# The start of a two-layer kernel on one core: placement of sixteen partial sums, the weight split, the first products and the additions

## What was changed

The sums of the sequences 0 and 1 go to the upper half of bank PB, those of 2 to 13 to the three banks of PT, and those of 14 and 15 to the lower half of PB, after the first addition has read it. None is in PS, so the gate products of chunk 0 don't wait for additions; those of chunk 1 (PT) wait for the fourth. VectorE makes five additions in place of four: of 2, 4, 4, 4 and 2 sequences (the first three before the recurrence, the last two behind steps 0 and 1). GpSimd takes one power of 128 x 8 for each quarter where it took two of 128 x 4, and begins to split the weights when VectorE has the row terms. The first chunk's six products with the high part are issued ahead of the three with the low part.

```diff
--- before.py
+++ after.py
@@ -249,6 +249,11 @@
 
         RSZ = [VP[:, T * 32:(T + 1) * 32] for T in range(TILES)]
         RSM = [VP[:, 32 * t:32 * t + 65 * (B - 1) + 1:65] for t in range(2)]
+        def value_sums(b, n):
+            at = (b + 2) // 4 - 1
+            bank = PT[:, at * 512:(at + 1) * 512] if 0 <= at < 3 else PB
+            return bank[:, (b + 2) % 4 * 128:((b + 2) % 4 + n) * 128]
+
         CST = [COLS[:, n * B:(n + 1) * B] for n in range(3)]
         XV = X[:, :].rearrange("p (t d) -> p t d", d=D)
 
@@ -406,9 +411,9 @@
                 pool.wait_ge(a_var, q + 1)
                 g.tensor_scalar(RS[:, cols], MV[:, TILES:][:, cols], EPS, None, ALU.add).then_inc(a_rs, 1)
                 pool.wait_ge(a_rs, q + 1)
-                for t in range(2):
-                    g.tensor_tensor(RSM[t][:, 4 * q:4 * q + 4], RS[:, cols][:, t::2], EPST[:, 0:4], ALU.pow
-                                    ).then_inc(a_rstd, 1)
+                rsz = VP[:, 260 * q:260 * q + 260].rearrange("p (b c) -> p b c", c=65)[:, :, 0:64:32]
+                g.tensor_tensor(rsz, RS[:, cols].rearrange("p (b t) -> p b t", t=2),
+                                EPST[:, 0:QUARTER].rearrange("p (b t) -> p b t", t=2), ALU.pow).then_inc(a_rstd, 1)
 
             def rstd_scan(c):
                 pool.wait_ge(b_var, c + 1)
@@ -430,6 +435,7 @@
             for q in range(4):
                 rstd_quarter(q)
             pool.wait_ge(ld_w, 16)
+            pool.wait_ge(a_rows, 3)
             g.tensor_copy(WH[:, :], W[:, 0:SPLIT * 128]).then_inc(small_split, 1)
             pool.wait_ge(small_split, 1)
             g.tensor_tensor(WL[:, :], W[:, 0:SPLIT * 128], WH[:, :], ALU.subtract).then_inc(small_split, 1)
@@ -861,7 +867,7 @@
             for T in range(TILES):
 
                 if T % QUARTER == 0:
-                    pe.wait_ge(a_rstd, 2 * (T // QUARTER) + 2)
+                    pe.wait_ge(a_rstd, T // QUARTER + 1)
                 j = T % 4
                 ins = mm(PA[32 * j:32 * j + 32, 0:128], RSZ[T], X[:, T * D:(T + 1) * D], start=(T < 4),
                          stop=(T >= TILES - 4), tile_position=(0, 32 * j), skip_group_check=True)
@@ -875,14 +881,6 @@
             pe.wait_ge(a_cp, 2)
             mm(PA[:, 0:B], w(WV0), CST[1], start=True, stop=True).then_inc(a_mm, 1)
             pe.wait_ge(a_cp, 3)
-            for b in range(B):
-
-                bank = PS[:, b // 4 * 512:b // 4 * 512 + 512] if b < 12 else PT[:, 0:512]
-                ins = mm(bank[:, b % 4 * 128:b % 4 * 128 + 128], CST[2][:, b:b + 1].broadcast_to([P, P]), w(WO0),
-                         start=True, stop=True)
-                if b % 4 == 3:
-                    ins.then_inc(a_mm, 1)
-
             def turn_scan(c):
                 pe.wait_ge(norm, 4 * c + 4)
                 if not begins(c):
@@ -895,9 +893,20 @@
 
             def inputs_part(p, par):
                 pe.wait_ge(lo, p + 1)
+                pe.wait_ge(x1_done, 4)
                 cols = ncols(p, CHUNK)
                 for k, n in ((2, WC), (1, WI), (0, WF)):
                     three(GATE[par][k], wh(n), wl(n), YHI[:, cols], YLO[:, cols], start=True)
+
+            def first_inputs():
+                cols = slice(0, CHUNK)
+                pe.wait_ge(hi, 1)
+                for k, n in ((2, WC), (1, WI), (0, WF)):
+                    mm(GATE[0][k], wh(n), YHI[:, cols], start=True, stop=False, skip_group_check=True)
+                    mm(GATE[0][k], wl(n), YHI[:, cols], start=False, stop=False, skip_group_check=True)
+                pe.wait_ge(lo, 1)
+                for k, n in ((2, WC), (1, WI), (0, WF)):
+                    mm(GATE[0][k], wh(n), YLO[:, cols], start=False, stop=False, skip_group_check=True)
 
             def cell_part(t, par, half):
                 pe.wait_ge(cell, 3 * t + 1)
@@ -913,11 +922,16 @@
                 if more:
                     inputs_part(p + 1, 1 - par)
 
+            for b in range(B):
+
+                if b == 14:
+                    pe.wait_ge(x1_done, 1)
+                ins = mm(value_sums(b, 1), CST[2][:, b:b + 1].broadcast_to([P, P]), w(WO0), start=True, stop=True)
+                if b % 4 == 1 or b == B - 1:
+                    ins.then_inc(a_mm, 1)
             turn_scan(0)
             pe.wait_ge(small_split, 2)
-            pe.wait_ge(x1_done, 3)
-            inputs_part(0, 0)
-            pe.wait_ge(x1_done, 4)
+            first_inputs()
             with pe.Fori(0, CHUNKS // 2 - 1) as k:
                 scan_pair(2 * k, 0)
                 scan_pair(2 * k + 1, 1)
@@ -1347,31 +1361,36 @@
                 cols = slice(q * QUARTER, (q + 1) * QUARTER)
                 mean_variance(v, ch.did, ch.settle, BN[:, q * QUARTER * 6:(q + 1) * QUARTER * 6], MV[:, cols],
                               MV[:, TILES:][:, cols], NMR[:, cols]).then_inc(a_var, 1)
-            dve.wait_ge(a_rstd, 8)
+            dve.wait_ge(a_rstd, 4)
             for t in range(2):
                 v.scalar_tensor_tensor(NMR[:, t * B:(t + 1) * B], MV[:, t:TILES:2], -1.0, RSM[t], ALU.mult, ALU.mult
                                        ).then_inc(a_rows, 1)
             dve.wait_ge(a_rows, 2)
             v.tensor_tensor(CST[0], NMR[:, 0:B], NMR[:, B:2 * B], ALU.add).then_inc(a_rows, 1)
 
-            def add_values(q):
-                bank = PS[:, q * 512:(q + 1) * 512] if q < 3 else PT[:, 0:512]
-                dve.wait_ge(a_mm, 4 + q)
-                xs = X[:, q * 1024:(q + 1) * 1024].rearrange("p (b h d) -> p b h d", h=2, d=D)
-                v.tensor_tensor(xs, xs, bank.rearrange("p (b d) -> p b d", d=D).unsqueeze(2).broadcast_to([P, 4, 2, D]),
-                                ALU.add).then_inc(x1_done, 1)
+            def add_values(count, b, n):
+                dve.wait_ge(a_mm, 3 + count)
+                xs = X[:, b * 256:(b + n) * 256].rearrange("p (b h d) -> p b h d", h=2, d=D)
+                sums = value_sums(b, n).rearrange("p (b d) -> p b d", d=D)
+                v.tensor_tensor(xs, xs, sums.unsqueeze(2).broadcast_to([P, n, 2, D]), ALU.add).then_inc(x1_done, 1)
 
 
             chs = Chain(dve, b_stats)
             PER_SCAN = 4 + 5
 
-            def scan_stats(c):
+            def scan_moments(c):
                 chs.at(PER_SCAN * c)
                 for t in range(4):
                     chs.did(v.bn_stats(BNC[:, t * 6:(t + 1) * 6], X[:, bass.ds((4 * c + t) * D, D)]))
+
+            def scan_variance():
                 chs.settle()
                 mean_variance(v, chs.did, chs.settle, BNC, MEAN, VAR, SPREAD).then_inc(b_var, 1)
                 assert chs.n == PER_SCAN, chs.n
+
+            def scan_stats(c):
+                scan_moments(c)
+                scan_variance()
 
             def scan_norm(c):
                 dve.wait_ge(b_rstd, c + 1)
@@ -1386,17 +1405,18 @@
                 v.tensor_tensor(YLO[:, ncols(c, CHUNK)], PA[:, :], YHI[:, ncols(c, CHUNK)], ALU.subtract
                                 ).then_inc(lo, 1)
 
-            add_values(0)
+            add_values(1, 0, 2)
             dve.wait_ge(x1_done, 1)
             scan_stats(0)
-            add_values(1)
-            scan_norm(0)
-            add_values(2)
-            scan_low(0)
-            add_values(3)
+            add_values(2, 2, 4)
             dve.wait_ge(ld_vec, 16)
             v.tensor_copy(C, VEC[:, 4:5].broadcast_to([P, S])).then_inc(cell, 1)
-            scan_stats(1)
+            scan_norm(0)
+            dve.wait_ge(x1_done, 2)
+            scan_moments(1)
+            scan_low(0)
+            scan_variance()
+            add_values(3, 6, 4)
             scan_norm(1)
 
 
@@ -1418,7 +1438,15 @@
                 if ahead > 1:
                     scan_norm(p + 2)
 
-            with dve.Fori(0, CHUNKS - 2) as p:
+            scan_step(0)
+            add_values(4, 10, 4)
+            scan_low(1)
+            scan_stats(2)
+            scan_step(1)
+            scan_norm(2)
+            add_values(5, 14, 2)
+            dve.wait_ge(x1_done, 5)
+            with dve.Fori(1, CHUNKS - 2) as p:
                 scan_pair(p)
             scan_pair(CHUNKS - 2, 1)
             scan_pair(CHUNKS - 1, 0)
```

## The program it belongs to

```python
# x: (16, 256, 128)
def L0_attn(x, w_qkv, w_o):            # x is the normalised input
    qkv = einsum("bsd,fd->bsf", x, w_qkv)                     # one head
    attention = softmax(einsum("bhqd,bhkd->bhqk", q, k) * SCALE, axis=1)   # axis 1 has length 1
    values = einsum("bhqk,bhkd->bhqd", attention, v)
    return einsum("bsf,of->bso", values, w_o)

def L0_ffn(x, wf, uf, bf, wi, ui, bi, wc, uc, bc, wo, uo, bo, in_c):
    def step(c, xt):
        ft = sigmoid(xt @ wf.T + c @ uf.T + bf)
        it = sigmoid(xt @ wi.T + c @ ui.T + bi)
        gt = tanh(xt @ wc.T + c @ uc.T + bc)
        return ft * c + it * gt
    c_final = scan(step, in_c, x)
    return tanh(x @ wo.T + c_final @ uo.T + bo)

x = x + L0_attn(layernorm(x)); x = x + L0_ffn(layernorm(x))
x = x + L1_attn(layernorm(x)); x = x + L1_ffn(layernorm(x))
```

## The kernel as it stood

| what | value |
|---|---|
| median time of three runs | 929.11 us |
| time of the profiled execution | 929.8 us |
| its span in the profile | 927.9 us |
| TensorE busy, VectorE busy, GpSimd busy | 885.8, 746.9, 572.1 us |
| product with the column sums (L873) starts | 20.22 us |
| the first two turns: PA from ROT (L892) | 29.66 and 37.19 us |
| first high part (ScalarE L622) | 30.35 to 30.95 us |
| first gate product (L855); first product with the cell (L905) | 31.81; 35.39 us |
| second, third and fourth time that the cell's products start | 38.33, 42.18, 45.23 us |
| second pair's first activations (L628) | 42.92 us |

### One profiled run, no edit

The page is one execution under the profiler, slowest core; times in us unless marked ns, Lnnn a source line. Parts: engine busy times, 40 slices in busy tenths (PEclk is TensorE's granted clock), DMA queues, the critical chain, the costliest instruction groups (busy, mean ns, idle before and its releaser), DMA issues.

```text
span 927.9 us, 19248 instructions
## 1 busy us (share of the span) xinstructions
PE 885.8 (95%) x5228; PEld 697.6 (75%) x5228; DVE 746.9 (80%) x1625; ACT 554.5 (60%) x909; POOL 572.1 (62%) x672
## 2 busy tenths in 40 slices
PE   3888799999999999999999999999999999999998
PEld 2666577777777777787887887887887887888886
DVE  5886867888888977898798798798798798796664
ACT  0344366777776777655656656656655656655554
POOL 6121675565566678676667567567567567566665
PEclk9999789999999999999999999999999999999999
DMA  9200224333333333344334434334334334344431
GB/s 346 90 0 1 35 38 59 52 55 50 54 49 56 52 56 100 111 129 125 122 122 132 122 123 132 119 124 135 116 123 135 119 123 132 123 130 125 135 126 57
DMA packets 65567, 93.57 MB, mean 101 GB/s; under 512 B 11088, under 2 KB 30672, under 8 KB 65264
## 3 DMA queue, kind: packets, MB, share of 16 engines
q1 hardware_dynamic: 65432, 92.89, 36.6%
q10 hardware_dynamic: 88, 0.10, 0.1%
HBM read 77.15 MB, written 3.15 MB: 87 GB/s over the span
## 4 chain that ended last, share of the span: by engine, by line
PE 87%; DVE 5%; ACT 3%; POOL 2%; issue 1%; DMA 1%; SPq 0%; ACTq 0%; POOLq 0%; DVEq 0%
PE PS L855 7%; PE PS L856 7%; PE PS L857 6%; PE PT L855 6%; PE PT L857 6%; PE PT L856 6%; PE PB L1272 6%; PE PB L1274 6%; PE PB L1271 6%; PE PS L1018 4%; PE PB L1054 3%; PE PT L1041 3%; PE PT L1043 3%; PE PS L1001 2%; PE PS L1020 2%; PE PB L1058 1%
## 5 line engine op out<-in xcount | busy, mean ns | idle before, releaser
L1794 DVE TENSOR_TENSOR BUF<-PS,CWB 128x512 f32<-128x512 f32 x256 | 175.4, 685 | 82.7 <-ACT PS L789 80.6
L789 ACT ACTIVATE PS<-PS 128x512 f32<-128x512 f32 x256 | 149.1, 582 | 144.0 <-PE PS L857 143.1
L1476 DVE TENSOR_REDUCE PRS<-PS 128x2 fp32r<-128x512 f32 (+1 forms) x192 | 128.8, 686 | 23.6 <-PE PS L1001 15.2
L1802 DVE TENSOR_TENSOR BUF<-BUF,PT 128x512 f32<-128x512 f32 x192 | 131.9, 687 | 9.8
L563 POOL TENSOR_TENSOR PRX<-BUF,PRX 128x512 fp32r<-128x512 f32 x64 | 83.8, 1309 | 51.9 <-ACT PRX L799 51.6
L563 POOL TENSOR_TENSOR WL<-BUF,WH 128x512 fp32r<-128x512 f32 x64 | 82.8, 1294 | 52.8 <-ACT WH L799 52.6
L563 POOL TENSOR_TENSOR PRY<-BUF,PRY 128x512 fp32r<-128x512 f32 x64 | 83.4, 1302 | 49.6 <-ACT PRY L799 49.6
L681 ACT ACTIVATE BUF<-PT 128x1536 f32<-128x1536 f32 x64 | 92.9, 1451 | 28.3 <-PE PT L1043 28.3
L855 PE MATMUL PS<-YHI,GUH 128*128 (+1 forms) x264 | 104.8, 397 | 0.0
L856 PE MATMUL PS<-YLO,GUH 128*128 (+1 forms) x264 | 103.7, 393 | 0.0
L857 PE MATMUL PS<-YHI,GUL 128*128 (+1 forms) x264 | 103.3, 391 | 0.0
(11 more groups left out here) (373 smaller groups left out, 2199.7 us busy)
## 6 DMA issues: line engine op xcount, KB each, us to landing
CWB<-CWD SPq DMA_DIRECT2D x512, 128.0 KB, 2.8
YLO<-YHI SPq DMA_DIRECT2D x96, 48.0 KB
YLO<-HL SPq DMA_DIRECT2D x94, 48.0 KB
GUW<-gu SPq DMA_DIRECT2D x1, 4224.0 KB, 16.4
WD<-wd SPq DMA_DIRECT2D x1, 2112.0 KB, 21.4
X<-x SPq DMA_DIRECT2D x4, 512.0 KB, 5.9
out<-X SPq DMA_DIRECT2D x8, 256.0 KB, 2.8
YHI<-HL SPq DMA_DIRECT2D x32, 48.0 KB
```

The costliest lines, as they stand in the source:

```text
L789: s.activation(EG[u % 3], EG[u % 3], ACT.Silu).then_inc(e_silu, 1)
L1476: v.tensor_reduce(M2[gr % 2][:, at:at + 32 * (512 // k):32], PS[:, bank * 512:(bank + 1) * 512].rearrange("p (j k) -> p j k", k=k), AX.X, ...
L1794: v.tensor_tensor(SIL[u % 2], EG[u % 3], CW[u % SLOTS], ALU.mult).then_inc(e_act, 1)
L1802: v.tensor_tensor(PRF[u % 4], SIL[u % 2], EU[u % 3], ALU.mult).then_inc(e_prod, 1)
```

## On the chip

Run time went down by 0.54%.

The changed kernel takes 923.86 us (median of 5 executions, 923.31 to 924.58) and the kernel before 929.15 us (median of 5, 928.53 to 929.8). The ratio is 0.9946 with a 95% interval of 0.9935 to 0.9957: 5.3 us less. The forecast was 926.1 us with 924.4 as its low end, so the gain was larger than the range allowed.

What follows compares the result with a forecast made beforehand. One chain of waits through the first gate product to the recurrence was taken as the bound: 3.8 us won, about 1.3 given back, net 2.5, plus half a chance of up to 1.3 from the clock. Forecast 926.1 us, range 924.4 to 928.0.

Steps and rivals of the forecast that it cites:

- The weight split on GpSimd holds up VectorE's small operations: Before the sums' products: three VectorE additions freed of GpSimd take about 0.5 us together, winning 1.7 us; products start near 19.9.
- One power of 128 x 8 saves 0.4 us: Last quarter's powers: two of 1.03 us give way to one of 128 x 8 at 1.68, saving 0.4 us.
- Fewer sums ahead of a smaller first addition: First addition covers two sequences, perhaps 0.65 instead of 1.22 us, and starts a microsecond sooner after the first product.
- TensorE's 32 products for the sums hold back the turn to 26.6 us: Before the turn: the sums' products run 6.7 us and hold it back to 26.6 instead of 29.66; gate products near 28.0.
- normalising ends by 26.0: Ahead of the turn: normalising ends by 26.0 us, before TensorE's sums, which were taken to hold back the turn.
- Issuing the high part first saves 0.7 us: From turn to first gate product, which took 2.15 us: issuing the high part first saves about 0.7 us.
- The additions behind the steps 0 and 1 give back about 1.3 us: In the recurrence: additions of 1.22 and 0.65 us against VectorE idle of 0.4 and 0.2 give back about 1.3 us.
- Gate products 3.8 us sooner: Start of the first gate products: near 28.0 us instead of 31.81, 3.8 us won, which should last to the end.
- one chain of waits from the statistics through the first gate product to the recurrence: Where the change acts: waits run from statistics to first gate product (31.81 us) and recurrence (35.39); later work depends on it.
- half a chance: Nine gate products, 3.58 us mostly at 1.2 GHz: shorter idling may avoid or delay the fall, worth up to 1.3 us.
- The strongest way to the other side: First recurrence steps: clock falls to 1.2 GHz for two pairs, additions cost full 1.9 us, ending at about 931 us.

## Looking back

### Why the prediction was right in most parts and too small in the sum

The main cause of the measured gain: VectorE reaches the first step of the recurrence 5.7 us sooner. Its queue must first normalise chunk 1 (a chunk is two sequences), and that starts at 30.32 us in place of 36.01. Of this, 3.47 us are won before the low part of chunk 0 (27.51 in place of 30.98 us): 0.4 by the single powers, 1.7 by the later weight split, 1.4 by the smaller first addition. The other 2.22 us are won behind it, because an addition and the statistics of chunk 1 no longer stand between that low part and the normalising. The two additions moved into the recurrence take back 1.1 us. So the recurrence ends 4.54 us sooner (87.56 to 83.02), and this lasts to the end: in a second pair of profiles, with low stretches of the clock alike, the spans were 926.2 and 921.6 us, and executions of equal mean granted clock (0.993) took 928.03 and 923.71 us on average. The remaining 0.7 us of the 5.3 between the medians is within what the clock does from one execution to the next. Without them the changed kernel would have been at 924.5 us, just inside the range.

The 2.22 us are read from the timelines; no run puts that addition and those statistics back.

Point by point:

- *The weight split on GpSimd holds up VectorE's small operations, worth 1.7 us; the sums' products start near 19.9 us.* Right. The addition took 0.18 us in place of 1.74, the products started at 19.93. With the wait put into the kernel before alone, the first products of the attention that wait for their keys came 1.78 us sooner; with it taken out of the changed kernel alone, 1.63 us later. From VectorE's first small operation to the product with the column sums it is 3.22 us without the wait and 1.50 with it. The Trainium skill, "GPSIMD Engine Reference", section "Specifications", has GpSimd's SBUF interfaces shared with VectorE, with contention when a VectorE instruction has two SBUF inputs. The trace agrees: the addition of two SBUF rows beside the split ended within 0.03 us of it.
- *One power of 128 x 8 saves 0.4 us.* Right: VectorE's next operation started at 16.61 in place of 17.00 us.
- *Fewer sums ahead of a smaller first addition.* Right: 1.26 us from the first sums' product to the addition in place of 2.12, and 0.69 us for the addition in place of 1.22. Together 1.4 us.
- *TensorE's 32 products for the sums hold back the turn to 26.6 us, and the gate products start near 28.0.* Near in time (26.19 and 27.62 us), not in the cause. The turn followed the normalising of chunk 0, which ended at 26.13. The sums took 6.4 us in this profile and ended about then. In the run with the two late additions cut down they ended at 25.19, TensorE stood idle for 1.04 us until the normalising was done, and the turn came at 26.23 all the same; in two other variants it waited 0.55 and 0.70 us. So the turn came 3.47 us sooner and not 3.1, and the step hung on VectorE. That "normalising ends by 26.0" was the better half of it.
- *Issuing the high part first saves 0.7 us.* Right: with the old order put back alone the gate products and the end of the recurrence came 0.6 us later, 0.7 counted from the turn.
- *The additions behind the steps 0 and 1 give back about 1.3 us.* Right within 0.2 us. The lead shrank by 1.07 us, from 5.61 (second cell products, 38.33 to 32.72) to 4.54 at the end of the recurrence; with both additions cut to one column the recurrence ended 1.2 to 1.3 us sooner.
- *Gate products 3.8 us sooner, so the recurrence 3.8 us sooner.* This step failed. The sum took the gate products for what sets the first step. In the kernel before it was VectorE. Its queue had an addition of 1.2 us and four statistics of 0.9 us between the low part of chunk 0 and the normalising of chunk 1. From that low part to that normalising took 5.03 us (30.98 to 36.01); in the changed kernel it takes 2.81 (27.51 to 30.32), since the statistics stand in the wait for the high part and the addition in the wait for GpSimd's powers. The 2.2 us so won come on top of the 3.47 by which the low part itself is sooner, and they were in no term of the forecast: 3.47 + 2.22 - 1.15 = 4.54, not 3.8 - 1.3 = 2.5 (the 1.15 are the 1.07 of the additions and 0.08 ahead of them). The forecast spoke of one chain of waits from the statistics through the first gate product to the recurrence. The chain that the profile of the kernel before gives leaves out the gate products (start, length, what):

```profile
30.98 0.69 DVE YLO L1386
31.67 1.12 DVE X L1361
32.79 0.20 DVE VPS L1398
33.00 0.79 DVE LN L1371 x4
...
34.96 1.03 POOL LN L417
...
36.27 0.86 DVE ROT L1381 x3
...
37.19 0.67 PE PA L892 x4
```

- *With half a chance the clock doesn't fall for the gate products, worth up to 1.3 us.* The clock was at 1.00 there in both profiles of the changed kernel and in four variants of it. But the gain was booked on the wrong side, and even in full it would have made the forecast 2.5 + 1.3 = 3.8 us. The kernel before ran these products at 0.50 in one profile and at 1.00 in another, and its second step began at 38.33 and 38.24 us. So that part of the forecast that rested on this half chance came near the measured time by luck. What the full clock did for the changed kernel is that TensorE kept up: its first activations were there about when the normalising ended (the product of the gates starts at 31.35 us, the normalising at 30.32 took 1.11). What a low clock would have cost it there no run shows. An estimate is 1.4 us, the difference between 3.58 and 2.16 us for the nine products, since the old order's delay of the same products passed on whole.
- *The strongest way to the other side, a clock that falls in the first steps of the recurrence.* It didn't come about in the changed kernel. It did in the kernel before with its idle time filled: six products took 2.89 in place of 1.56 us, and the recurrence ended 1.13 us later.

The later stages were not in the sum. There the kernel before had 17 us at 1.2 GHz in the profile that the forecast was made from and some 7 and 3.4 us in its next one, with executions from 926.6 to 930.91 us in all. The Trainium skill, "TensorE: Matmul & The Clock Gate", section "Part 1: The HAM clock gate", calls the number of slow products at a kernel's start run-variable. The two profiles of the kernel before show such a difference at its first gate products, from 31.8 us on: the granted clock was 0.50 for most of them in one and 1.00 in the other.

### What to carry to other kernels

When a stage starts sooner, ask which queue delivers its second input: here the gate products were the plain reading, but the first step stood behind VectorE's preparation of the next chunk. The chain of waits in the profile went there, and an addition moved away from there won time that the forecast had at nothing. A queue that holds up a stage in one profile need not be the one to blame either: look for a run in which it was done early. Small operations of one engine beside a large one of an engine that shares its access to SBUF can be ten times as long (1.74 us against 0.18); a wait that only reorders the two was worth 1.7 to 1.8 us. A forecast from one profile of a kernel whose TensorE idles now and then should carry a microsecond or two for where the low clock falls in other executions.

### What the runs showed of the hardware that was not expected

- Two profiles of one and the same kernel had some 17 us and some 7 us at 1.2 GHz that began in the same wait, the one that ends near 107.5 us. In the first, TensorE was busy 11.2 of the 12 us from 112 to 124 us and the granted clock stayed at 0.51.
- Filling idle time of TensorE with products did not keep the clock up: in the kernel before so filled there was no low stretch at 31 to 35 us, as there was none in its second profile without filling, and one came at 38 us.
- A VectorE addition of 128 x 16 took 1.74 and 1.78 us beside GpSimd's subtraction of 128 x 768 in two kernels, and 0.18 us without it. GpSimd's subtraction took 1.80 to 1.84 us with and 1.80 to 1.82 us without the VectorE operation beside it: only VectorE paid.
